# A three-layer graph network on one core: programs by beats, edge nodes fetched in batches, the last output steps moved

## The diff under test

- A unit now takes beats: an edge unit two (its own product in the first, the product of its messages in the second), a plain unit one. All five programs walk over beats.
- A layer begins with 21 plain units, each of the first 18 edge units is followed by two plain ones, the nineteenth by one, and the single tile ends the layer.
- The columns of edge node numbers are fetched one a beat for twelve beats, the other 28 in the edge units' stretch; they are turned into addresses in five batches of eight, each with a semaphore of its own. The stores of the slot numbers come in pairs, after their edge units.
- The comparisons of the second count go from VectorE to ScalarE, as signs; TensorE counts with two products for each tile instead of three, and four scaled additions take the counts out.
- The output norm runs four beats behind instead of five, and its store follows a beat sooner.
- The shift of the last two units is added by VectorE, not GpSimd.

```diff
-    LEAD = len(plain_units) - 2 * len(edge_units) - 1
+    LEAD = len(plain_units) - 2 * len(edge_units) + 2
+    BEHIND = [2] * (len(edge_units) - 2) + [1, 0]
...
+    for no in range(UNITS):
+        BEGINS[BEATS] = no
+        BEATS += 2 if ORDER[no % UL][0] < ET else 1
+        ENDS[BEATS - 1] = no
+    EDGE_AT = [beat for beat, no in BEGINS.items() if ORDER[no % UL][0] < ET]
+    def due(beat):
+        return Unit(BEGINS.get(beat, -1))
+    def done(beat):
+        return Unit(ENDS.get(beat, -1))
...
+        BATCH = 8
+        BATCHES = -(-ET // BATCH)
+        KNOWN_BEAT = [EDGE_AT[BATCH // 2 * b] - 4 for b in range(BATCHES)]
+        NODE_BEAT = [4 + t if t < BATCH + 4 else EDGE_AT[(t - BATCH - 4) // 2] + 1 + t % 2 for t in range(ET)]
+        PUT_BEAT = [EDGE_AT[t // 2 + 1] + 2 if t < ET - 2 else LAYER - 1 for t in range(ET)]
+        LATE = UNITS - 2
...
-            for T in range(-1, UNITS):
-                ahead, u = Unit(T + 1), Unit(T)
+            for T in range(-1, BEATS):
+                ahead, u, edge = due(T + 1), due(T), done(T)
...
                 if u.exists:
                     product_self(u, 0)
+                if edge.exists:
+                    product_mean(edge, 0)
                 if ahead.exists:
                     sum_messages(ahead, 1)
                 if u.exists:
                     product_self(u, 1)
-                    product_mean(u, 0)
-                    product_mean(u, 1)
+                if edge.exists:
+                    product_mean(edge, 1)
...
+            def sign_tile(t):
+                i = ET + t
+                act.wait_ge(counted, i - HB + 1)
+                nc.scalar.activation(tiles_above[i % HB], tile_row, ACT.Sign, bias=key_hi[1][:, t:t + 1])
+                nc.scalar.activation(places_from[i % HB], place_row, ACT.Sign,
+                                     bias=key_lo[1][:, t:t + 1]).then_inc(split_out, 1)
...
-                old = Unit(T - 5)
+                old = done(T - 4)
                 if old.exists:
                     out_norm(old, 0)
                     out_norm(old, 1)
-                old = Unit(T - 4)
+                old = done(T - 3)
                 if old.exists:
                     out_mean(old)
...
             def add_shift(u):
+                if u.no >= LATE:
+                    return
...
-                    if T == NODE_SLOT + t // NODES_A_SLOT:
+                    if T == NODE_BEAT[t]:
...
-                    if T == PUT_SLOT + t // PUTS_A_SLOT:
+                    if T == PUT_BEAT[t]:
...
+            def add_late_shift(u):
+                if u.no < LATE:
+                    return
+                dve.wait_ge(gained, u.upto)
+                dve.wait_ge(shifted, u.no)
+                moved = shift[:, u.l:u.l + 1, :].to_broadcast([P, u.n, D])
+                nc.vector.tensor_tensor(y[u.r2][:, 0:u.n, :], y[u.r2][:, 0:u.n, :], moved, ALU.add).then_inc(shifted, 1)
```

More of the change, by code:

```diff
@@ L40, in build_program @@
     plain_units = [tuple(range(t, min(t + 2, NT))) for t in range(ET, NT, 2)]
-    LEAD = len(plain_units) - 2 * len(edge_units) - 1
-    assert LEAD >= 18
+    UL = len(edge_units) + len(plain_units)
+    UNITS = L * UL
+    LEAD = len(plain_units) - 2 * len(edge_units) + 2
+    assert LEAD >= 21
+    BEHIND = [2] * (len(edge_units) - 2) + [1, 0]
     ORDER = plain_units[:LEAD]
     for i, tiles in enumerate(edge_units):
[L45 to L48, removed]
+        first = LEAD + sum(BEHIND[:i])
+        ORDER += [tiles, *plain_units[first:first + BEHIND[i]]]
+    ORDER += plain_units[-1:]
+    assert len(ORDER) == UL
     AHEAD = [sum(len(t) for t in ORDER[:i]) for i in range(UL)]
+    BEGINS, ENDS, BEATS = {}, {}, 0
+    for no in range(UNITS):
[3 more added lines that the diff above has]
+    EDGE_AT = [beat for beat, no in BEGINS.items() if ORDER[no % UL][0] < ET]
+    LAYER = BEATS // L
+    def due(beat):
+        return Unit(BEGINS.get(beat, -1))
+    def done(beat):
+        return Unit(ENDS.get(beat, -1))
     class Unit:
@@ L194, in build_program @@
         count_a, count_b = ps_s[0][:, 0:NT], ps_s[1][:, 0:NT]
+        signs_a, signs_b = ps_s[0][:, 0:NT + 1], ps_s[1][:, 0:NT + 1]
+        W_BEAT = {1: 3, 2: 24, 3: 32, 4: 40, 5: 48}
+        W_DIAG = (2, 4)
+        BATCH = 8
[3 more added lines that the diff above has]
+        PUT_BEAT = [EDGE_AT[t // 2 + 1] + 2 if t < ET - 2 else LAYER - 1 for t in range(ET)]
+        COUNT_BEAT = 0
+        COUNTS_A_BEAT = 3
+        TABLE_BEAT = COUNT_BEAT + 1 + -(-ET // COUNTS_A_BEAT)
+        SRC_AHEAD = 6
+        LATE = UNITS - 2
+        assert all(NODE_BEAT[t] < KNOWN_BEAT[t // BATCH] - 1 for t in range(ET)) and TABLE_BEAT + 3 < LEAD - 1 and PUT_BEAT[0] > TABLE_BEAT + 4
+        assert PUT_BEAT[-1] + 2 < EDGE_AT[len(edge_units)] - SRC_AHEAD
         ident_in_sem, const_in_sem = sem("ident_in_sem"), sem("const_in_sem")
@@ L205, in build_program @@
         rowtab_stored, node_stored, slot_stored = sem("rowtab_stored"), sem("node_stored"), sem("slot_stored")
-        nodes_found, slots_put, src_found = sem("nodes_found"), sem("slots_put"), sem("src_found")
+        nodes_found = [sem(f"nodes_found{b}") for b in range(BATCHES)]
+        slots_put, src_found, keys_known = sem("slots_put"), sem("src_found"), sem("keys_known")
         nodes_known, table_turned, table_done = sem("nodes_known"), sem("table_turned"), sem("table_done")
@@ L223, in build_program @@
         o_root, o_move, o_done = sem("o_root"), sem("o_move"), sem("o_done")
[L226 to L238, removed]
         def rows(dram, u):
@@ L318, in sync_program @@
             sp.dma_start(rowtab_dram, rows_out.rearrange("t c p -> t (c p)")).then_inc(rowtab_stored, 16)
-            for T in range(-5, UNITS + 3):
-                for stage_, ahead in ((store_x, 2), (load_h, 3), (load_residual, -1), (load_rowtab, 5), (store_h, -3)):
-                    u = Unit(T + ahead)
+            for T in range(-5, BEATS + 3):
+                for stage_, ahead in ((store_x, 2), (load_h, 3), (load_residual, -1), (load_rowtab, 5)):
+                    u = due(T + ahead)
                     if u.exists:
                         stage_(u)
-                for w, at in W_SLOT.items():
+                if done(T - 3).exists:
+                    store_h(done(T - 3))
+                for w, at in W_BEAT.items():
                     if T == at - 4:
                         load_weight(w)
-                if T == TABLE_SLOT + 1:
+                if T == TABLE_BEAT + 2:
                     sp.wait_ge(table_done, 3)
@@ L336, in tensor_program, with count_signs @@
         def tensor_program(pe):
+            def count_signs(i):
+                pe.wait_ge(split_out, i + 1)
+                begin, end = i % ET == 0, i % ET == ET - 1
+                pe.matmul(signs_a, ones_short[:], tiles_above[i % HB], start=begin, stop=end)
+                pe.matmul(signs_b, places_from[i % HB], tiles_above[i % HB], start=begin, stop=end).then_inc(counted, 1)
             def count_tile(i):
@@ L340, in count_tile @@
                 above, from_ = tiles_above[i % HB], places_from[i % HB]
-                begin, end = i % ET == 0, i % ET == ET - 1
+                begin, end = i == 0, i == ET - 1
                 pe.matmul(count_a, ones_short[:], above[:, 0:NT], start=begin, stop=False)
@@ L431, in tensor_program @@
                 for i in range(ET):
-                    if T == COUNT_SLOT + 1 + i // COUNTS_A_SLOT:
+                    if T == COUNT_BEAT + 1 + i // COUNTS_A_BEAT:
                         if i == 0:
                             pe.wait_ge(table_done, 1)
-                        count_tile(ET + i)
+                        count_signs(ET + i)
                 if ahead.exists:
@@ L443, in tensor_program @@
                     product_self(u, 1)
-                    product_mean(u, 0)
-                    product_mean(u, 1)
-                if T == TABLE_SLOT:
+                if edge.exists:
+                    product_mean(edge, 1)
+                if T == TABLE_BEAT + 1:
                     pe.wait_ge(count_read, 2)
@@ L454, in center @@
                 if w > 0:
-                    act.wait_ge(squared, Unit(W_SLOT[w] + c).ahead)
+                    act.wait_ge(squared, Unit(max(no for beat, no in ENDS.items() if beat < W_BEAT[w] + c)).upto)
                 if w in W_DIAG:
@@ L510, in take_sum_high @@
                 if u.eno > 0:
-                    before = Unit(u.no - (3 if u.tiles[0] > 0 else UL - 3 * (len(edge_units) - 1)))
+                    before = due(EDGE_AT[u.eno - 1])
                     act.wait_ge(z_ready, before.ahead + j + 1)
                 nc.scalar.copy(sT_hi[j][:], sumT[j][:]).then_inc(e_high, 1)
+            def sign_tile(t):
[4 more added lines that the diff above has]
+                                     bias=key_lo[1][:, t:t + 1]).then_inc(split_out, 1)
             def out_mean(u):
@@ L553, in scalar_program @@
```

(78 more changed lines are left out.)

## The program it belongs to

```python
params = [(Wl0, bl0, Wr0, g0, b0), (Wl1, bl1, Wr1, g1, b1), (Wl2, bl2, Wr2, g2, b2)]
h, residual = x, 0.0
for Wl, bl, Wr, g, b in params:
    h = residual + _sage_conv(h, src, dst, Wl, bl, Wr)
    h = _layer_norm(h, g, b)
    h = _prelu(h, a_prelu)
    residual = h
return _layernorm(x + h)
...
def _sage_conv(h, src, dst, Wl, bl, Wr):
    msg = h[src]
    s = segment_sum(msg, dst, num_segments=N_NODES)
    cnt = segment_sum(ones, dst, num_segments=N_NODES)
    return (s / maximum(cnt, 1.0)) @ Wl.T + bl + h @ Wr.T
```

## Baseline

| what | value |
| --- | --- |
| median of 3 runs | 2153.39 us (2153.33 to 2155.93) |
| profiled execution | 2155.8 us, span 2154.0 us |
| busy over the span | PE 95%, DVE 81%, POOL 70%, ACT 55% |
| PE busy, 0 to 200 us | 148.65 of 200 us |
| PE busy, 300 to 700 us | 400 of 400 us |
| PE busy, 2100 to 2120 and 2120 to 2154 us | 9.35 and 0.00 us |
| POOL busy, 300 to 600 us | 256.65 of 300 us |

### Its profile

How to read it: one execution, slowest core, us unless ns; L and a number is a source line. 1 busy time by engine, 2 the same in 40 slices (tenths; PEclk the granted TensorE clock), 3 DMA queues, 4 the chain that set the end, 5 groups by cost and what they waited for, 6 DMA issues and landing times.

```text
span 2154.0 us, 31040 instructions
## 1 busy us (share of the span) xinstructions
PE 2052.4 (95%) x10342; PEld 1693.0 (79%) x10342; DVE 1748.0 (81%) x2656; ACT 1194.4 (55%) x2485; POOL 1506.4 (70%) x1198
## 2 busy tenths in 40 slices
PE   6778999999999999999999999999999999999991
PEld 4566888888888878888888888888788888888881
DVE  7558798899987688777777777789889999899992
ACT  3434455445444455444444444458877777777775
POOL 2886788888876556555555555468888888788876
PEclk8989999999999999999999999999999999999996
DMA  5346666676666545444444444355655555555542
GB/s 178 135 139 207 225 202 225 220 226 209 209 210 207 176 162 177 150 147 147 147 149 149 149 149 149 124 191 195 214 210 200 192 197 198 188 204 196 189 156 99
DMA packets 180943, 387.46 MB, mean 180 GB/s; under 512 B 20108, under 2 KB 20553, under 8 KB 180783
## 3 DMA queue, kind: packets, MB, share of 16 engines
q1 hardware_dynamic: 142222, 271.80, 36.6%
q0 software_dynamic: 38560, 113.67, 15.8%
HBM read 220.81 MB, written 164.79 MB: 179 GB/s over the span
## 4 chain that ended last, share of the span: by engine, by line
PE 82%; POOL 8%; DVE 4%; issue 4%; ACT 1%; DMA 0%; POOLq 0%; SPq 0%; ACTq 0%; DVEq 0%
PE ps_z L374 67%; PE ps_t L355 8%; PE ps_s L367 5%; POOL y L638 3%; POOL node_found L679 2%; DVE y L762 1%; POOL out L655 1%; PE ps_z L392 1%; POOL rstd L632 1%; DVE o_sb L809 1%; POOL hin L603 1%; POOL orstd L644 1%; DVE hout L767 0%; DVE sumT L716 0%; ACT hT_hi L476 0%
## 5 line engine op out<-in xcount | busy, mean ns | idle before, releaser
L374 PE MATMUL ps_z<-w_hi,hT_hi 128*128 128x512 f32 x1884 | 766.8, 407 | 1.5 <-DVE y L762 1.5
L374 PE MATMUL ps_z<-w_lo,hT_hi 128*128 128x512 f32 x1884 | 750.0, 398 | 0.0
L374 PE MATMUL ps_z<-w_hi,hT_lo 128*128 128x512 f32 x1884 | 747.2, 397 | 0.0
L488 ACT ACTIVATE junk<-ps_z 128x512 f32<-128x512 f32 x471 | 280.8, 596 | 781.7 <-DVE ps_z L754 633.5
L638 POOL TENSOR_TENSOR y<-y,shift 128x1024 f32<-128x1024 f32 (+1 forms) x237 | 573.5, 2420 | 188.6 <-DVE y L762 185.5
L767 DVE SCALAR_TENSOR_TENSOR hout<-hout,slope_less,y 128x1024 f32<-128x1024 f32 (+1 forms) x237 | 427.7, 1804 | 3.6 <-ACT hout L503 3.6
L374 PEld LDWEIGHTS ps_z<-w_hi,hT_lo 128*128 128x128 f32 x1884 | 356.8, 189 | 86.6
L374 PEld LDWEIGHTS ps_z<-w_lo,hT_hi 128*128 128x128 f32 x1884 | 357.6, 190 | 76.3
L374 PEld LDWEIGHTS ps_z<-w_hi,hT_hi 128*128 128x128 f32 x1884 | 358.2, 190 | 75.3 <-DVE y L762 2.0
L632 POOL TENSOR_TENSOR rstd<-veps,minus_half 128x2 f32<-128x2 f32 (+1 forms) x237 | 249.4, 1052 | 238.7 <-ACT veps L494 237.9
L754 DVE TENSOR_TENSOR ps_z<-ps_z,bias_rows 128x512 f32<-128x512 f32 x314 | 215.1, 695 | 211.3 <-PE ps_z L374 202.3
(11 more groups left out here) (127 smaller groups left out, 2213.0 us busy)
## 6 DMA issues: line engine op xcount, KB each, us to landing
h_scratch<-hout SPq DMA_DIRECT2D x156, 512.0 KB
hin<-h_scratch SPq DMA_DIRECT2D x156, 512.0 KB
x_by_slot<-hin SPq DMA_DIRECT2D x78, 512.0 KB
o_sb<-x_by_slot SPq DMA_DIRECT2D x78, 512.0 KB, 3.7
rowtab<-edge_row_table SPq DMA_DIRECT2D x60, 256.0 KB
stage<-in_WrT SPq DMA_DIRECT2D x3, 1024.0 KB
stage<-in_WlT SPq DMA_DIRECT2D x3, 1024.0 KB
hin<-in_x,node_get POOLq DMA_INDIRECT x157
```

What stands on the lines that cost most here:

```text
L374: mm = pe.matmul(acc, a[:, k, :], ww[:, k, :], start=start, stop=stop and k == KC - 1 and a is a_lo)
L488: nc.scalar.activation(junk[j][:], ps_z[u.r2][:, j, :], ACT.Square, accum_out=ssq[u.r2][:, j:j + 1]).then_inc(squared, 1)
```

## Expected

GpSimd's chain was taken to bound the first 200 us and the drain, TensorE to be busy from 300 to 700 us: 2153.4 - 43 (lead) - 10 (drain) = about 2100 us, range 2086 to 2120 in 8 cases of 10.

## On the chip

About level: a run takes 0.3% less time than it did.

The kernel took 2147.5 us (median of 9 runs, 2144.45 to 2151.22) against 2153.95 us before: a ratio of 0.997, 95% interval 0.9961 to 0.9979. It is faster, by 6.5 us, where 53 were forecast. The first lines are from the page of the kernel after (busy time and share, and one group of instructions: busy us, mean ns, idle us before them and what ended it).

The account below looks back on a forecast made before the run.

Parts of the forecast that it names:

- The lead: Start of layer one: three of four fetches drop out of each GpSimd beat, 11.29 to about 7.5 us; gain 43 us.
- The drain: End of the kernel: norm one step nearer, two shifts off GpSimd, long edge unit covering part; gain 10 us in all.
- the norm one beat nearer: In the drain: one step nearer removes one slot of 8.47 us on GpSimd.
- From 300 to 700 us TensorE is busy throughout, so beats bring nothing there: Stretch from 300 to 700 us: TensorE never waits, so beats by themselves gain nothing; no term in the sum.
- GpSimd as the danger there: Middle of layer one: twelve DMAs for eleven; if GpSimd lags, 14 periods lose some 4 us each, about 2156 us; slower 0.03.

## Review

### Why the prediction was wrong

**The main cause of the small gain.** 53 us were forecast and 6.5 us measured. The lead, the plain units that begin layer one, won 46.7 us, as was meant, and two other moves of the same change gave most of it back. In layer one the 28 fetches of node numbers that went out of the lead met, among the edge units, the splitting of the later layers' weights by VectorE and the batches that turn node numbers into addresses, and TensorE fell back 19 us there; in layer three the output norm, one beat nearer, cost TensorE 12.5 us. With the norm put back by a beat and the weights moved behind the last fetch, and all else as changed, the kernel took 2118.45 us in place of 2147.5: 35 us faster than the kernel before.

**The lead: right.** Forecast were 43 us, from three of four fetches dropped out of each of GpSimd's beats (11.29 to 7.5 us). Measured were 7.78 us a beat, and at TensorE's product number 424 of 7092, late in the lead, the kernel was 46.7 us ahead. With all fetches put back into the lead, 36.6 us of it went: 28 fetches of 1.27 us would be 36. The other 10 us belong to other parts of the change and were not taken apart.

**The drain: the sum right by luck, its cause not.** Forecast were 10 us, mostly for the norm one beat nearer, which was to save a whole beat of 8.47 us; measured 10.7 behind the last product. But with the norm put back the drain grew by only 2.4 us. The other 8 belong to the rest of the change there (the edge unit near the end, the shifts on VectorE), which was not taken apart.

**"From 300 to 700 us TensorE is busy throughout, so beats bring nothing there": this step failed.** A stretch in which TensorE is always busy can't win, but it can lose, and the change put work into it. Between products 624 and 1224, among layer one's edge units, TensorE fell back 18.8 us. The prediction named GpSimd as the danger there (twelve transfers in place of eleven for an edge unit and two plain ones) and put it at nothing in its sum; the weights it did not name. For the transfers alone that was right: with the weights gone from those beats, and the twelve transfers there, the loss was 0.6 us. And with the fetches gone but the weights in the same beats, it was 2.4. The loss belongs to the two together. The mechanism is seen in the trace: TensorE's waits from 195 to 440 us come to 12.7 us, 10.4 of them, and the longest (3.78 us), for the low half of a unit's input that VectorE makes. VectorE is late where one of its two-input instructions runs into GpSimd's 2.4 us shift: the first split of each of the four weights took 3.63 to 3.66 us in place of 0.75, and a small product of a batch 3.00 in place of 0.17. Behind the longest wait the granted clock stood at 0.56 for some 5 us, in which products came 0.43 us apart in place of 0.23. The number of long splits goes with the loss: with the fetches put back into the lead one of the four weights began with a long split, and none did in the kernel before; with the batches alone moved three beats earlier all four still did, and 11.7 us were lost. The long product of a batch is not enough by itself: with the weights moved away it still took 2.99 us and TensorE did not wait. Why the fetches bring the first splits into the shift was not taken apart; that they make GpSimd later is likely, and not shown.

**The norm was priced for the drain only: this step failed too.** The same line of code runs in every beat of layer three. There ScalarE's mean, three beats behind, came to wait in its own beat for VectorE's sum (25.1 us from 1600 to 2090 us), and a loop over VectorE, GpSimd and ScalarE took 28.90 us for three units, longer than TensorE's work. TensorE waited 11.2 us there; with the norm put back, alone, none, and the kernel took 2139.25 us. So the step that wins 2.4 us in the drain costs 12.5 us ahead of it.

**Not foreseen and not settled.** At the start of layer three TensorE loses some 10 us against the kernel before, in every variant (8.5 to 10.1). As changed, only 0.8 us of it go in the plain units there (18.7 us ahead at product 4824, 17.9 at 5112); the rest falls around the first edge units, from 1540 to 1610 us, and no run took it apart. 3.0 us went in layer two, also without an explanation. The 5.0 us lost at the end of layer one's lead belong partly to the first node batch: with the batches three beats earlier 1.5 us were lost there.

### What to carry to other kernels

Work that is moved out of a waiting stretch lands in another one: price it where it lands, together with what already stands there, and not by the total of one engine, since two additions that are nearly free alone (0.6 and 2.4 us here) cost 19 together. A stage that is brought one step nearer to shorten a drain can be paid for in every step of the steady state, as the norm was here; look for the wait that it makes there before the drain is counted. And a change of many parts is read well by a table of how far ahead the bottleneck engine is at the same piece of work: gains and losses of tens of microseconds hid behind a sum of 6.

### What the runs showed of the hardware that had not been expected

A VectorE instruction that began before GpSimd's shift, by the profile, did not end before it. The 128 x 8 product began at 287.25 us, while GpSimd was still issuing a DMA (286.32 to 287.78 us in its timeline), and ended only at 290.25, after the shift that GpSimd began at 287.81: 3.00 us in all. The DMA alone does not explain it, since the two-input instruction just before, from 287.05 us, ran within the same DMA in 0.17 us. The four long splits have the same picture: they began 0.66 to 0.69 us before a shift and ended 0.56 us after it. What held them before the shift began is not shown, and the profile's times on GpSimd are rough.
